# Decoder layer on eight cores: the second attention's value product spread over four 32-column groups of TensorE

### Which function is being tuned?

```python
# x, ctx: (64, 128, 256) float32
x = layernorm(x + self_attention(x))      # 16 heads of 64, causal, with a learned relative bias
x = layernorm(x + cross(x, ctx))          # the second attention, below
x = layernorm(x + moe(x))                 # 8 experts, top 2

def cross(q, kv):                         # 16 heads of 16 columns each, T = 128
    qh, kh, vh = heads(q @ Wq.T), heads(kv @ Wk.T), heads(kv @ Wv.T)
    scores = where(causal, (qh / 4) @ kh.T, -1e9)
    out = softmax(scores) @ vh            # (T, T) @ (T, 16) for each head
    return concat_heads(out) @ Wo.T
```

### What does the change do?

In `weigh_pair`, for the second attention, a matmul writes to the group of 32 PSUM rows (and of array columns) given by h, 0 to 3, where before it was given by the slot; the two slots of a pair add up in the same 128 columns of `ps_av`, where before two heads of one slot did. The matmuls are also issued slot by slot instead of head by head. The number and shapes of the matmuls stay. The eviction to `ax` takes 128 rows by 128 columns instead of 64 rows by 256. The zeros in `vx` move, so `vx` is filled by eight copies of 64 columns a group instead of two of 256, and the rows of `wo_s` are reordered, by eight transfers of 32 rows by 256 instead of one of 256 rows by 256.

```diff
--- before.py
+++ after.py
@@ -515,8 +515,11 @@
 
                     sp.dma_start(wp_s[:, :].rearrange("p (c n) -> p c n", n=E),
                                  wproj.rearrange("(c p) n -> p c n", p=P)).then_inc(ld_wp, 16)
-                    sp.dma_start(wo_s[:, :].rearrange("p (c n) -> p c n", n=E),
-                                 xwo_t.rearrange("(c p) n -> p c n", p=P)).then_inc(ld_wo, 16)
+
+                    for chunk in range(2):
+                        for i in range(4):
+                            rows = xwo_t.rearrange("(c a b e d) n -> c a e b d n", c=2, a=2, b=2, e=2)[i // 2, chunk, i % 2]
+                            sp.dma_start(wo_s[32 * i:32 * i + 32, chunk * E:(chunk + 1) * E], rows).then_inc(ld_wo, 16)
                     sp.dma_start(bproj_s[:, :], bproj.rearrange("(a n) -> a n", a=1).to_broadcast([P, E])).then_inc(ld_bproj, 16)
                     load_w(EARLY)
                     load_w(EARLY + 1)
@@ -657,7 +660,7 @@
                 elif what == "WO":
                     te.wait_ge(av_out["B"], 4 * g + 2 * seqs(it)[-1] + 2)
                     if g == 0:
-                        te.wait_ge(ld_wo, 16)
+                        te.wait_ge(ld_wo, 16 * 8)
                     for s in seqs(it):
                         for c in range(KC):
                             last = nc.tensor.matmul(F[:, s * E:(s + 1) * E], ax[:, c * N2 + s * T:c * N2 + (s + 1) * T],
@@ -761,20 +764,23 @@
                     te.wait_ge(ev["V"], 4 * g + m // 2 + 1)
                 else:
                     te.wait_ge(ev["VX"], g + 1)
-                for h in range(4):
-                    for j in range(2):
-                        rhs = prob_t[(k + j) % 2][:, h * T:(h + 1) * T]
-                        if kind == "A":
+                if kind == "A":
+                    for h in range(4):
+                        for j in range(2):
                             s, head = h // 2, 2 * (h % 2) + j
                             col = (m // 2 % 2) * 512 + s * 256 + head * DQ
                             last = nc.tensor.matmul(AV[64 * j:64 * j + 64, h * T:(h + 1) * T],
-                                                    v_s[:, col:col + DQ], rhs, start=True, stop=True)
-                        else:
-
-                            s, hb, c = (m + j) // 4, (m + j) % 4, h // 2
-                            col = s * H * 32 + (8 * c + 2 * hb + h % 2) * 32
-                            last = nc.tensor.matmul(AV[32 * hb:32 * hb + 32, c * T:(c + 1) * T], vx[:, col:col + 32], rhs,
-                                                    start=h % 2 == 0, stop=h % 2 == 1)
+                                                    v_s[:, col:col + DQ], prob_t[(k + j) % 2][:, h * T:(h + 1) * T],
+                                                    start=True, stop=True)
+                else:
+
+
+                    for j in range(2):
+                        for h in range(4):
+                            s, hb = (m + j) // 4, (m + j) % 4
+                            col = s * H * 32 + (8 * (hb // 2) + 2 * h + j) * 32
+                            last = nc.tensor.matmul(AV[32 * h:32 * h + 32, 0:T], vx[:, col:col + 32],
+                                                    prob_t[(k + j) % 2][:, h * T:(h + 1) * T], start=j == 0, stop=j == 1)
                 last.then_inc(summed[kind], 1)
 
             for t in range(FIRST, END):
@@ -889,9 +895,8 @@
                 else:
                     if q == 0:
                         need(act, pe["WO"], g)
-                    s, r = q // 2, 64 * (q % 2)
-                    dst = ax[r:r + 64, :].rearrange("p (c s t) -> p c s t", c=2, s=2)[:, :, s, :]
-                    nc.scalar.activation(dst, AV[r:r + 64, 0:2 * T].rearrange("p (c t) -> p c t", c=2), ACT.Copy).then_inc(av_out["B"], 1)
+                    s, c = q // 2, q % 2
+                    nc.scalar.activation(ax[:, c * N2 + s * T:c * N2 + (s + 1) * T], AV[:, 0:T], ACT.Copy).then_inc(av_out["B"], 1)
 
             for t in range(FIRST, END):
                 first, second, third = table.get(t, ([], [], []))
@@ -1034,9 +1039,12 @@
                     if g == 0:
 
                         dve.wait_ge(const_pool, 3)
+
                     for s in range(2):
-                        dst = vx[:, s * 512:(s + 1) * 512].rearrange("p (h a d) -> p h a d", a=4, d=XD)[:, :, 0:4:3, :]
-                        last = nc.vector.tensor_copy(dst, F[:, s * E:(s + 1) * E].rearrange("p (h a d) -> p h a d", a=2, d=XD))
+                        src = F[:, s * E:(s + 1) * E].rearrange("p (c a b e d) -> p a b c e d", c=2, a=2, b=2, e=2)
+                        dst = vx[:, s * 512:(s + 1) * 512].rearrange("p (a c e b f d) -> p a b f c e d", a=2, c=2, e=2, b=2, f=2)
+                        for hb2, hb1 in ((0, 0), (0, 1), (1, 0), (1, 1)):
+                            last = nc.vector.tensor_copy(dst[:, hb2, hb1, hb1], src[:, hb2, hb1])
                     last.then_inc(ev["VX"], 1)
                 elif what == "WON":
                     c = slice(seqs(it)[0] * E, (seqs(it)[-1] + 1) * E)
```

### What did one profiled run look like?

The page is one execution under the profiler, slowest core; times in us unless marked ns, Lnnn a source line. Parts: engine busy times, 40 slices in busy tenths (PEclk is TensorE's granted clock), DMA queues, the critical chain, the costliest instruction groups (busy, mean ns, idle before and its releaser), DMA issues.

```text
span 370.9 us, 8508 instructions; the slowest of 8 cores (360.5 to 370.9 us)
## 1 busy us (share of the span) xinstructions
PE 331.2 (89%) x2864; PEld 297.6 (80%) x2864; DVE 238.8 (64%) x981; ACT 214.1 (58%) x703; POOL 119.9 (32%) x129
## 2 busy tenths in 40 slices
PE   0278699999899999999899999998998998999994
PEld 0277589897897879889788999997887887888894
DVE  1566577675756597576677754857466768876734
ACT  2345366683667277566736985566459645964400
POOL 2233122431234233442412533532333553262112
PEclk9869969999999999999999999999998999999679
DMA  7967764656320124242011042150000000000000
GB/s 180 279 205 168 222 201 141 180 179 153 108 69 1 58 79 134 83 135 58 3 59 57 31 139 63 40 161 0 2 2 1 2 3 1 30 2 1 30 0 28
DMA packets 20055, 30.45 MB, mean 82 GB/s; under 512 B 2230, under 2 KB 9910, under 8 KB 20014
## 3 DMA queue, kind: packets, MB, share of 16 engines
q1 hardware_dynamic: 20014, 29.93, 27.6%
HBM read 19.96 MB, written 9.96 MB: 81 GB/s over the span
## 4 chain that ended last, share of the span: by engine, by line
PE 63%; issue 9%; DVE 7%; DMA 7%; ACT 5%; POOL 5%; SPq 3%; DVEq 0%; POOLq 0%
PE ps_f L544 10%; PE ps_f L545 9%; PE ps_f L546 9%; PE ps_t L747 7%; PE ps_s L732 7%; PE ps_mo L589 4%; DMA vx<-in_wk 4%; PE ps_mo L575 3%; POOL prob L1282 3%; PE ps_av L770 3%; ACT prob L871 3%; PE ps_av L776 3%; PE ps_f L630 2%; DMA bias<-bias_scratch 2%; PE ps_s L575 2%
## 5 line engine op out<-in xcount | busy, mean ns | idle before, releaser
L871 ACT ACTIVATE prob<-prob,low 128x128 f32<-128x128 f32 x256 | 99.7, 391 | 66.5 <-DVE low L1182 66.1
L1282 POOL TENSOR_TENSOR prob<-prob,inv 128x512 f32<-128x512 f32 x64 | 67.9, 1061 | 166.3 <-DVE inv L1191 166.2
L1202 DVE COPY prob_t<-ps_t 128x512 f32<-128x512 f32 x64 | 43.9, 686 | 27.1 <-PE ps_t L747 26.8
L871 ACT ACTIVATION_READ_ACCUMULATOR prob<-prob,low 128x1 f32 x256 | 47.9, 187 | 0.0
L747 PE MATMUL ps_t<-const,prob 128*128 128x128 f32 x256 | 41.5, 285 | 5.1 <-POOL prob L1282 4.5
L1182 DVE CUSTOM_DVE_ANT_0 prob<-ps_s,bias 128x128 f32<-128x128 f32 x128 | 29.5, 286 | 15.5 <-PE ps_s L732 9.9
L747 PEld LDWEIGHTS ps_t<-const,prob 128*128 128x128 f32 x256 | 28.5, 142 | 13.1 <-POOL prob L1282 9.1
L1182 DVE CUSTOM_DVE_ANT_0 prob<-ps_s,const 128x128 f32<-128x128 f32 x128 | 29.3, 285 | 5.0 <-PE ps_s L732 4.9
L589 PE MATMUL ps_mo<-wp_s,at 128*128 128x256 f32 x128 | 29.4, 382 | 0.0
L1001 DVE TENSOR_TENSOR c_s<-ps_f,const 128x512 f32<-128x512 f32 x32 | 21.4, 683 | 8.4 <-PE ps_f L630 6.5
L630 PE MATMUL ps_f<-toep,r_st 120*128 120x256 f32 x64 | 14.8, 329 | 13.1 <-DVE r_st L989 9.2
(11 more groups left out here) (182 smaller groups left out, 931.7 us busy)
## 6 DMA issues: line engine op xcount, KB each, us to landing
bias_scratch<-c_s SPq DMA_DIRECT2D x32, 256.0 KB, 2.7
bias<-bias_scratch SPq DMA_DIRECT2D x32, 256.0 KB, 3.3
raw<-in_x_t SPq DMA_DIRECT2D x4, 256.0 KB, 3.9
at<-in_wv SPq DMA_DIRECT2D x2, 512.0 KB, 10.3
raw<-in_ctx_t SPq DMA_DIRECT2D x4, 256.0 KB, 3.2
wp_s<-in_wproj SPq DMA_DIRECT2D x1, 1024.0 KB, 11.1
x<-in_wfc_t SPq DMA_DIRECT2D x4, 256.0 KB, 3.6
xn<-in_x SPq DMA_DIRECT2D x4, 256.0 KB, 3.4
```

What stands on the lines that cost most here:

```text
L871: nc.scalar.activation(p[:, h * T:(h + 1) * T], p[:, h * T:(h + 1) * T], ACT.Exp, bias=low[k % 2][:, h:h + 1], scale=-1.0, accum_out=total ...
L1202: nc.vector.tensor_copy(prob_t[k % 2][:, :], TP[:, :]).then_inc(prob_out[kind], 1)
L1282: nc.gpsimd.tensor_tensor(p, p, inv[k % 2][:, :].unsqueeze(2).to_broadcast([P, 4, T]), ALU.mult).then_inc(normed[kind], 1)
```

### What were the times without the change?

| | |
|---|---|
| median of 3 runs | 372.44 us (372.2 to 376.37) |
| profiled execution, its time | 372.69 us |
| its span, slowest core (core 2) | 370.9 us |
| spans of the 8 cores | 360.5 to 370.9 us |
| TensorE matmul busy | 331.2 us (89%) |
| TensorE weight load busy | 297.6 us (80%) |
| VectorE busy | 238.8 us (64%) |
| ScalarE busy | 214.1 us (58%) |
| GpSimd busy | 119.9 us (32%) |
| chain that ended last, by engine | PE 63%, issue 9%, DVE 7%, DMA 7%, ACT 5%, POOL 5%, SyncE queue 3% |
| granted TensorE clock, core 2 | 0.958 mean |

### What was expected?

TensorE was taken to bound the kernel between 130 and 335 us, with the value product on the chain. The terms -4 + 0.5 + 1.2 = -2.3 us gave 370.0 us, range 366.0 to 374.0.

### What happened to the run time?

Slower: a run takes 1.5% more time than it did.

The changed kernel takes 378.21 us (median of 6 runs, 376.84 to 379.72) against 372.82 us before (6 runs); the ratio is 1.0152, 95% interval 1.0115 to 1.0189. It is slower by 1.5%, where 370.0 us was forecast. For the kernel before this mean is 367.1 us at a granted clock of 0.971 (19 runs), for the changed kernel 372.3 us at 0.950 (6 runs).

What follows compares the result with a forecast made beforehand.

Steps and rivals of the forecast that it cites:

- The size of the gain: Second attention's value product: a pair falls from 1.00 to 0.65 us with four column groups, saving 0.35 us.
- The worth of the gain: Second attention's value product: of 5.6 us saved over 16 pairs, 4 us counted, ten pairs being on the chain.
- Mostly off the chain: VectorE's copies into vx: two become eight of some 0.17 us, about +0.5 us a group, +0.5 us in all.
- The small loads: Load of wo_s: seven more issues at some 0.35 us, +2 us, partly swallowed by the queue, counted at +1.2 us.
- The way to the other side that was named: Value product with four groups no faster than two, eight issues delay first bias transfer 3 to 4 us: 376 us.
- The chance of "within 2%": Whole kernel: within 2% 0.91, faster by over 2% 0.05, slower by over 2% 0.04.

### Why was the prediction wrong?

The main cause of the slower kernel is TensorE's clock, for which the forecast had no term; next to it stand the eight small loads of the output weight. On the mean of the eight cores of the profiled executions, 2.6 us are lost at the start (the loads), 2.2 us are won where the clock stays at full speed (the regrouped matmuls of eight of the sixteen pairs of slots; a slot is four heads of attention), and 5.4 us are lost behind slot 48 of 64. In this last part a core spends 29.6 us at half clock, where it spent 13.3 us before.

Part by part, by the mean span of the eight cores (367.1 us before, granted clock 0.971): the regrouped matmuls alone come to 367.2 us at clock 0.959, the eight small copies into vx alone add 2.7 us (369.8 us, clock 0.965), and the eight small loads alone add 3.1 us (370.2 us, clock 0.967). The sum is +5.9 us; the whole change measured +5.2 us (372.3 us at 0.950), and on the slowest core 378.2 against 372.8 us. By the ratios of the slowest core, the parts are -0.8%, +1.5% and +0.9%, together +1.6%, and the whole is +1.5%. So the copies and the loads cost more than forecast by either count, while the matmuls alone gain between nothing and 0.8% (the ratio is from only 3 of 11 runs).

- **The size of the gain, right, and a little more than forecast.** The forecast had a pair of slots fall from 1.00 to 0.65 us, with four 32-column groups of the array side by side instead of two. In the chain of waits it fell to 0.57 us, so 0.43 us a pair are saved and not 0.35. (The Trainium skill, "TensorE: Matmul & The Clock Gate", Part 3, tells of column tiles that run side by side; the trace agrees, with 16 passes in 0.57 us against 1.00.)
- **The worth of the gain, wrong: no term for the clock.** It was put at 4 us over 16 pairs, because ten of them were links of the chain. While the clock stayed at full speed most of it arrived: the eight pairs up to slot 48 save 8 x 0.43 = 3.4 us of TensorE, and 2.3 us came off the time there with the matmuls changed alone. Behind slot 48 the same kernel takes 2.6 us longer than the kernel before (114.6 against 112.0 us), with 22.7 us at half clock against 13.3. Whatever the other eight pairs save there, the clock takes.
- **"Mostly off the chain" for the copies into vx, wrong.** They were counted at +0.5 us in all. Each takes 0.21 us, eight of them where two of 0.42 us stood. That is small, but the last group of them stands in VectorE's order ahead of the layernorm that TensorE waits for, and TensorE's idle time there grew from 1.15 to 1.89 us. Behind that, 0.6 to 2.2 us later, the clock fell to half for 10.2 us on seven of eight cores (before: on none for more than 3.4 us), so 25 us of the kernel ran at a granted clock of 0.80 instead of 0.98. That the idle time brings this fall was shown by filling it with seven matmuls that compute nothing needed, with all copies kept: the 10.2 us stretch went, and the mean fell from 372.3 to 369.7 us. The same copies put into the kernel before made it 1.5% slower (ratio 1.0146, 1.0047 to 1.0244). Moving the layernorm ahead of the copies did not help (371.7 us), as the idle time moved to the next thing behind them, 0.92 + 0.93 us. Against the copies as the only cause stands this: with the two old copies put back into the changed kernel, the 10.2 us stretch was left on one core of eight, but later stretches grew to 20.5 us on three cores, the slowest core gained nothing (379.2 us), and the mean fell by 1.2 us only, which is not clear of noise.
- **The small loads, a term that was mis-sized.** The eight issues were taken at 0.35 us each, with a part swallowed by a full queue, 1.2 us in the sum. They took 0.61 to 1.02 us each, 6.0 us in a row, and later issues did shrink (the one of 2.67 us to 0.43 us), so the bias transfer behind them is issued 3.2 us later on the mean of the cores, and the slots from slot 2 on start 1.7 to 2.6 us later. The forecast had slot 0 wait for this transfer; it is slot 2 that does, and slots 0 and 1 did not move. Alone in the kernel before, the loads cost 3.1 us on the mean, 0.9% by the ratio (1.0088), with no new fall of the clock from 300 to 325 us.
- **The way to the other side that was named** gave 376 us, close to what came, by another mechanism, and that is luck: it let the four groups run no faster than two, and they did run faster. Its second half, the issues pushing a bias transfer back by 3 to 4 us, was true (3.2 us), and belonged into the sum.
- **The chance of "within 2%" held**, but the range of 366 to 374 us did not, as the sum had no term for the clock although the profile before showed a granted clock of 0.958 on its slowest core.

What stays open: with the matmuls or the copies changed alone, some cores show half-clock stretches of 20.5 us behind 335 us and others 10.2 us in the same execution, with nearly the same work. The runs do not tell what decides it core by core. As the time is that of the slowest of eight, one such core is enough to set it: with the matmuls alone the slowest core takes 375 to 376 us in the runs at 377 us, and 368 to 369 us in those at 370, while the mean of the cores lies between 364.8 and 369.9 us in all of them.

### What carries over to other kernels?

When TensorE bounds a kernel and its clock is near full, read its idle time where the kernel is least busy before making a matmul shorter or putting small operations ahead of what TensorE waits for: here 0.74 us more of waiting in one place was followed by 10.2 us at half clock. A new layout may need more small copies and transfers: count them by their fixed cost, and ask of each what stands behind it in its queue. On a kernel timed by its slowest core, look at all cores, not at the mean gain.

### What did the runs show of the hardware that was not expected?

- Seven useless matmuls (1.73 us of TensorE) in an idle time of 1.89 us made the kernel faster by 2.6 us on the mean of the cores.
- Neither cause alone brings the fall everywhere: the mean clock from 300 to 325 us is 0.98 before, 0.92 with the shorter matmuls, 0.90 with the small copies, 0.80 with both.
- An issue of a wo_s transfer of 32 rows by 1 KB costs SyncE's queue 0.61 us and more, nearly as much as the one of 256 rows (0.72 us).
- Copying 64 columns from PSUM with VectorE takes 0.21 us and 256 columns 0.42 us. By estimate from these two, (0.42 - 0.21) / 192 is 1.1 ns a column, which leaves about 0.14 us a copy that does not depend on the columns.
